# Attention over graph edges as one flat loop over chunk-block pairs, with buffers by pair

## The diff under test

The attention's loops over chunks and blocks become one loop over pairs, unrolled by two. Each engine that needs it steps chunk, block and block end in registers after every pair (class Pair). One-hots, first-half messages, score tiles and the PSUM sum are doubled and alternate by pair. TensorE turns and spreads the next pair between the halves of this one's 16 sums. SyncE now loads each chunk's indices by DMA, signals that rows have landed, releases buffers, and copies a fixed number of list entries per chunk (class Runs). The number of pairs is computed ahead, in VectorE's first five operations of the step before. In the second layer, each unit's four gathers are counted on two semaphores instead of one. The diff, cut to its core:

```diff
+            ch.link(dve.tensor_copy(span_f[:, :, :], c.spans[0:1, 0:2 * z.NB].rearrange("o (s c) -> o s c", c=2)))
+            ch.link(dve.tensor_tensor(many[:, :], span_f[:, :, 1], span_f[:, :, 0], ALU.subtract))
+            ch.link(dve.tensor_reduce(total[:, :], many[:, :], AX.X, ALU.add))
+            ch.link(dve.tensor_scalar(c.couples[:, :], total[:, :], -1.0, None, ALU.add))
+            ch.link(dve.tensor_scalar(c.couples[:, :], c.couples[:, :], 1, None, ALU.arith_shift_right))
...
+class Pair:
+    def __init__(self, eng, c):
+        self.eng, self.c = eng, c
+        name = lambda n: eng.alloc_register(f"{c.phase}_{n}")
+        self.sc, self.b, self.hi, self.last = name("chunk"), name("block"), name("block_end"), name("last")
+        lo, hi = load_span(eng, c, 0)
+        eng.reg_mov(self.sc, 0)
+        eng.reg_mov(self.b, lo)
+        eng.reg_mov(self.hi, hi)
+    def chunk(self):
+        return self.eng.snap(self.sc, min_val=0, max_val=self.c.z.NB + 1)
+    def block(self):
+        return self.eng.snap(self.b, min_val=0, max_val=self.c.z.T - 1)
+    def step(self):
+        eng, shift = self.eng, self.c.z.T.bit_length()
+        lo, hi = load_span(eng, self.c, self.chunk() + 1)
+        eng.reg_mov(self.last, ((eng.snap(self.b) + ((1 << shift) + 1) - eng.snap(self.hi)) >> shift) & 1)
+        last = eng.snap(self.last)
+        eng.reg_mov(self.b, (eng.snap(self.b) + 1) * (1 - last) + lo * last)
+        eng.reg_mov(self.hi, eng.snap(self.hi) * (1 - last) + hi * last)
+        eng.reg_add(self.sc, self.sc, self.last)
+class Runs:
+    def __init__(self, sp, c, src_units, src_runs, listed, start=0):
+        z = c.z
+        name = lambda n: sp.alloc_register(f"{c.phase}_{n}")
+        self.sp, self.c, self.src_units, self.src_runs, self.listed, self.start = sp, c, src_units, src_runs, listed, start
+        self.n, self.e, self.hi, self.r, self.last, self.quota = (
+            name("listed_block"), name("unit"), name("unit_end"), name("entries"), name("unit_last"), name("quota"))
+        rounds = sp.value_load(c.rounds[0:1, 0:1], min_val=1, max_val=z.T * z.NE // z.SL + 1)
+        shift = 16
+        sp.reg_mov(self.quota, ((rounds * z.SL + 2 * z.SL + z.NB) * -(-(1 << shift) // z.NB)) >> shift)
+        sp.reg_mov(self.n, 0)
+        sp.reg_mov(self.r, 0)
+        self.load()
+    def load(self):
+        z, sp = self.c.z, self.sp
+        quarter = (z.T - 1) // 4
+        n = sp.snap(self.n, min_val=0, max_val=z.T - 1)
+        lo, hi = load_run(sp, self.c, sp.snap(((n & 3) + 1) * quarter - (n >> 2), min_val=0, max_val=z.T - 1))
+        sp.reg_mov(self.e, lo)
+        sp.reg_mov(self.hi, hi)
+    def some(self):
+        z, sp = self.c.z, self.sp
+        shift, wrap = z.NE.bit_length(), z.T.bit_length()
+        quarter = (z.T - 1) // 4
+        with sp.Fori(0, sp.snap(self.quota)):
+            sp.dma_start(self.src_runs[ds(sp.snap(self.r, min_val=0, max_val=self.src_runs.shape[0] - 1), 1), :],
+                         self.src_units[ds(sp.snap(self.e, min_val=0, max_val=z.NE - 1), 1), :]).then_inc(self.listed, 16)
+            sp.reg_add(self.r, self.r, 1)
+            sp.reg_mov(self.last, ((sp.snap(self.e) + ((1 << shift) + 1) - sp.snap(self.hi)) >> shift) & 1)
+            last = sp.snap(self.last)
+            sp.reg_mov(self.n, sp.snap(self.n) + last)
+            sp.reg_mov(self.n, sp.snap(self.n) * (1 - (((sp.snap(self.n) + ((1 << wrap) - z.T)) >> wrap) & 1)))
+            n = sp.snap(self.n, min_val=0, max_val=z.T - 1)
+            lo, hi = load_run(sp, self.c, sp.snap(((n & 3) + 1) * quarter - (n >> 2), min_val=0, max_val=z.T - 1))
+            sp.reg_mov(self.e, (sp.snap(self.e) + 1) * (1 - last) + lo * last)
+            sp.reg_mov(self.hi, hi)
+    def wait(self):
+        self.sp.wait_ge(self.listed, after(self.sp.snap(self.r) * 16 + self.start))
+        alone(self.c, self.sp)
+def couples_of(eng, c):
+    return eng.value_load(c.couples[0:1, 0:1], min_val=c.z.NB // 2 - 1, max_val=c.z.NB * c.z.T // 2)
...
-            r = sp.alloc_register(f"{c.phase}_entries")
-            sp.reg_mov(r, 0)
-            def list_block(b):
-                lo, hi = load_run(sp, c, b)
-                with sp.Fori(lo, hi) as e:
-                    sp.dma_start(src_runs[ds(sp.snap(r, min_val=0, max_val=T * z.NE - 1), 1), :],
-                                 src_units[ds(e, 1), :]).then_inc(run_st, 16)
-                    sp.reg_add(r, r, 1)
-            NQ = (T - 1) // 4
-            with sp.Fori(0, NQ) as it:
-                for j in range(4):
-                    list_block(NQ * (j + 1) - it)
-            list_block(0)
-            sp.dma_start(src_runs[ds(sp.snap(r, min_val=0, max_val=T * z.NE), 2 * z.SL), :],
-                         src_units[0:2 * z.SL, :]).then_inc(run_st, 16)
-            sp.wait_ge(run_st, after((sp.snap(r) + 1) * 16))
-            alone(c, sp)
+            with unless_wide(c, sp):
+                def load(sc, u):
+                    sp.dma_start(idx[u][:, :], c.src_all[:, ds(sc * K, K)]).then_inc(idx_in[u], 16)
+                for u in range(NR):
+                    load(u, u)
+                sp.sem_inc(rows_free, NR - 1)
+                runs = Runs(sp, c, src_units, src_runs, run_st)
+                r = sp.alloc_register(f"{c.phase}_pairs")
+                sp.reg_mov(r, 0)
+                wide = sp.alloc_register(f"{c.phase}_span")
+                with sp.Fori(0, z.NB // NR) as i:
+                    for u in range(NR):
+                        sc = NR * i + u
+                        sp.wait_ge(gathered[u], (i + 1) * 16 * K)
+                        alone(c, sp)
+                        sp.sem_inc(rows_in, 1)
+                        load(sc + NR, u)
+                        sp.wait_ge(msg_ready, after(sp.snap(r) * 2))
+                        alone(c, sp)
+                        sp.wait_ge(last_msg_ready, after(sp.snap(r) * 2))
+                        sp.sem_inc(rows_free, 1)
+                        lo, hi = load_span(sp, c, sc)
+                        sp.reg_mov(wide, (hi - lo) & ((1 << T.bit_length()) - 1))
+                        sp.reg_add(r, r, wide)
+                        runs.some()
+                sp.sem_inc(rows_in, 2)
+                for u in range(NR):
+                    sp.wait_ge(idx_in[u], after(16 * (z.NB // NR + 1)))
+                runs.wait()
...
+                less = couples_of(act, c)
+                at = Pair(act, c)
+                buf = act.alloc_register(f"{c.phase}_buffer")
+                def hold():
+                    act.reg_mov(buf, at.chunk() & (NR - 1))
+                    return act.snap(buf, min_val=0, max_val=NR - 1)
+                def scores(p, u):
+                    act.wait_ge(rows_in, after(at.chunk() + 1))
+                    act.activation(fb[p][:, :, :, :], c.factors[:, ds(at.block(), 1), :, :], ACT.Copy)
+                    act.activation(ab[p][:, :, :, 0, :], rows[:, ds(u, 1), :, D:], ACT.Exp, bias=c.less_top[:, 0:1])
+                    act.activation(ab[p][:, :, :, 1, :], rows[:, ds(u, 1), :, D:], ACT.Exp, bias=c.less_top[:, 1:2],
+                                   scale=NEG_SLOPE).then_inc(ab_ready, 1)
+                def multiply(t, p, h, u):
+                    act.wait_ge(w_ready, after(8 * t + 4 * h + 3))
+                    for n in range(H):
+                        last = act.activation(msg[p][h][:, KV:KV + 1, n, 0:HD], rows[:, ds(u, 1), h * HK + KV, n * HD:(n + 1) * HD],
+                                              ACT.Copy, scale=msg[p][h][:, KV, n, HD:])
+                    last.then_inc(last_msg_ready, 1)
+                hold()
+                scores(0, act.snap(buf, min_val=0, max_val=NR - 1))
+                old = act.alloc_register(f"{c.phase}_old_buffer")
+                with act.Fori(0, less + 1) as i:
+                    for p in range(2):
+                        t = 2 * i + p
+                        for h in range(2):
+                            act.wait_ge(turned, after(2 * t + h + 1))
+                            act.activation(oht[h][:, :], tp[h][:, :], ACT.Copy).then_inc(oht_ready, 1)
+                        act.reg_mov(old, buf)
+                        u = act.snap(old, min_val=0, max_val=NR - 1)
+                        multiply(t, p, 0, u)
+                        at.step()
+                        scores(1 - p, hold())
+                        multiply(t, p, 1, u)
...
+                def main(t, p, ahead):
+                    pe.wait_ge(acc_added, after(t + 1))
+                    for k in range(HK):
+                        last = add(t, p, 0, k)
+                    last.then_inc(main_done, 1)
+                    if ahead:
+                        turn(t + 1, 1 - p)
+                    for k in range(HK // 2):
+                        add(t, p, 1, k)
+                    if ahead:
+                        spread_factors(t + 1, 1 - p)
+                    for k in range(HK // 2, HK):
+                        last = add(t, p, 1, k)
```

(197 more changed lines are left out.)

51 lines of the change are left out of this document (2 added, 49 removed).

## The computation

```
# layer 0, attention: N=6250, H=4, D=64
e = leaky_relu((s_src + p_src)[src] + (s_dst + p_dst)[dst], 0.2)
ex = exp(e - segment_max(e, dst)[dst])
a = ex / segment_sum(ex, dst)[dst]
out = segment_sum(ft[src] * a[:, :, None], dst)
...
# layer 1, sums
agg = segment_sum((x @ M)[src], dst)
```

## The kernel as it stood

| | us |
|---|---|
| time, median of three runs | 5460.71 (5457.54 to 5464.03) |
| the profiled execution's own time | 5458.94 |
| its span | 5457.2 |
| TensorE, busy | 3932.0 (72%) |
| GpSimd, busy | 3434.5 (63%) |
| VectorE, busy | 2287.5 (42%) |
| ScalarE, busy | 1628.3 (30%) |
| first attention gather issued at | 234.4 |
| last attention gather issued at | 2327.6 |

### One profiled run, no edit

How to read it: one execution, slowest core, us unless ns; L and a number is a source line. 1 busy time by engine, 2 the same in 40 slices (tenths; PEclk the granted TensorE clock), 3 DMA queues, 4 the chain that set the end, 5 groups by cost and what they waited for, 6 DMA issues and landing times. The chain is left out here.

```text
span 5457.2 us, 86592 instructions
## 1 busy us (share of the span) xinstructions
PE 3932.0 (72%) x17861; PEld 2626.5 (48%) x17951; DVE 2287.5 (42%) x5853; ACT 1628.3 (30%) x4163; POOL 3434.5 (63%) x3577
## 2 busy tenths in 40 slices
PE   3466667667666666743899537999898987886867
PEld 2354555555555555532566414555555544453434
DVE  3455555666666666665222512333232322222211
ACT  1133444444444444443232501222121211120112
POOL 0277777777666666616222167777777777777774
PEclk8678888898988889865999778999999998897978
DMA  2244443333333333313322665555555555555553
GB/s 81 66 109 108 108 108 106 106 106 106 96 94 93 93 89 90 87 25 112 102 91 85 208 205 158 161 161 160 161 157 160 160 161 161 155 162 158 159 159 107
DMA packets 372892, 678.44 MB, mean 124 GB/s; under 512 B 157982, under 2 KB 225677, under 8 KB 372711
## 3 DMA queue, kind: packets, MB, share of 16 engines
q0 software_dynamic: 201152, 594.94, 39.0%
q1 hardware_dynamic: 136046, 50.25, 3.7%
q10 hardware_dynamic: 35641, 32.63, 1.9%
HBM read 616.23 MB, written 62.24 MB: 124 GB/s over the span
## 5 line engine op out<-in xcount | busy, mean ns | idle before, releaser
L1832 POOL DMA_INDIRECT sums_and_experts_rows<-rows_sums,sums_and_experts_idx x1760 | 1719.4, 977 | 590.1 <-issue 562.3
L567 POOL DMA_INDIRECT attend_bounded_rows<-rows_attention,attend_bounded_idx x1568 | 1483.7, 946 | 836.2 <-issue 608.6
L787 PE MATMUL attend_bounded_accp<-attend_bounded_msg,attend_bounded_oh 128*128 128x260 f32 x3904 | 1152.9, 460 | 346.5 <-DVE attend_bounded_msg L849 346.5
L787 PEld LDWEIGHTS attend_bounded_accp<-attend_bounded_msg,attend_bounded_oh 128*128 128x128 f32 x3904 | 887.8, 233 | 536.0 <-issue 363.4
L1881 PE MATMUL sums_and_experts_accp<-sums_and_experts_rows,sums_and_experts_oh 128*128 x1709 | 658.1, 423 | 341.3 <-SPq L1848 280.3
L2020 ACT ACTIVATE sums_and_experts_hid<-sums_and_experts_up,all_aff 128x512 f32<-128x512 f32 (+1 forms) x416 | 311.3, 752 | 1058.3 <-PE sums_and_experts_up L1922 563.3
L746 ACT ACTIVATE attend_bounded_msg<-attend_bounded_rows,attend_bounded_msg 128x64 f32<-128x64 f32 x1952 | 519.2, 337 | 287.6 <-DVE attend_bounded_msg L846 282.6
L1882 PE MATMUL sums_and_experts_accp<-sums_and_experts_rows,sums_and_experts_oh 128*128 x1752 | 525.3, 300 | 75.0 <-SPq L1848 72.9
L1881 PEld LDWEIGHTS sums_and_experts_accp<-sums_and_experts_rows,sums_and_experts_oh 128*128 x1752 | 183.6, 105 | 704.1 <-issue 572.5
L849 DVE TENSOR_TENSOR attend_bounded_msg<-attend_bounded_rows,attend_bounded_weight 128x768 f32<-128x768 f32 x488 | 465.4, 954 | 16.9
L741 ACT ACTIVATE attend_bounded_oht<-attend_bounded_tp 128x512 bf16<-128x512 bf16 x488 | 280.7, 594 | 613.6 <-PE attend_bounded_tp L769 608.1
(11 more groups left out here) (261 smaller groups left out, 3890.8 us busy)
## 6 DMA issues: line engine op xcount, KB each, us to landing
sums_and_experts_rows<-rows_sums,sums_and_experts_idx POOLq DMA_INDIRECT x1760, 3.1
attend_bounded_rows<-rows_attention,attend_bounded_idx POOLq DMA_INDIRECT x1568
experts_gelu_rows<-slot_rows SPq DMA_DIRECT2D x28, 516.0 KB, 3.8
collect_y<-results POOLq DMA_DIRECT2D x14, 896.0 KB, 7.3
rows_sums<-collect_thirds SPq DMA_DIRECT2D x7, 1344.0 KB, 5.2
src_runs<-src_units SPq DMA_DIRECT2D x438, 2.0 KB
sums_and_experts_own<-turned_rows ACTq DMA_DIRECT2D x53, 128.0 KB, 2.9
rows_attention<-project_rows SPq DMA_DIRECT2D x7, 910.0 KB, 4.2
```

What stands on the lines that cost most here:

```text
L567: pool.indirect_dma_start(rows[u][:, k, :], None, tab, bass.IndirectOffsetOnAxis(ap=idx[u][:, k:k + 1], axis=0)).then_inc(gathered[u][k * ...
L787: last = pe.matmul(accp[:, 0:H * A], oh[u % 2][h][:, k, :], msg[h][:, k, :, :].rearrange("p h a -> p (h a)"), start=(h == 0 and k == 0), s ...
L1832: pool.indirect_dma_start(rows[k][:, u, :], None, tab, bass.IndirectOffsetOnAxis(ap=idx[:, u, k:k + 1], axis=0)).then_inc(gathered[u], 16)
```

## Measured

New time over old: 1.1615, so slower.

The kernel took 6342.57 us (median of four, 6329.69 to 6344.23) against 5459.2 us before: a ratio of 1.1615, 95% interval 1.1601 to 1.1629, 883 us slower. The profiled execution's span was 6342.5 us, against 5457.2.

The account below looks back on a forecast made before the run. GpSimd's gathers, 9.96 us a chunk, were taken to bound the attention; of 138 us of buffer waits all but about 18 would go, from 5459.2 to 5340 us, 8 times in 10 between 5315 and 5430.

Parts of the forecast that it names:

- SyncE's handing on: In the attention stage, SyncE passing on chunks, with VectorE's register stepping, was to keep back about 18 of 138 us.
- 138 us of GpSimd's waiting: Of GpSimd's 608.6 us idle in the attention, waits for buffers, the most that the change could remove.
- the strongest way to slower: SyncE gates each chunk and copies list entries: at 11.5 us a chunk, 160 us added, 5620 us; slower had chance 0.08.
- a chunk's end with its span load: On VectorE before the change, shown as 2.43 us; cited beside the new register stepping, estimated at 1.5 us per pair.
- GpSimd's gathers, one every 1.245 us: In the attention from 700 to 1000 us, a chunk of eight costs 9.96 us; the change removes no gather.
- VectorE's register work after every pair: New stepping in the attention, estimated at 1.5 us, giving 7.0 us a pair and 10.2 us a chunk late in the stage.
- The second layer's two semaphores: Extra semaphores on the second layer's gathers should do nothing, those gathers being unchanged.

## Looking back

### Why the prediction was wrong, and where it was right

The main cause is SyncE. The change gave it three list entries to copy in every chunk, and finding the next entry costs it about 2.8 us of loads, register arithmetic and gaps each time. SyncE needed 15.2 us for a chunk on the mean of the stage (2958.6 us in 195 steps; 15.6 in one chunk followed from index load to index load), where GpSimd needs 9.96, and because it also announces a chunk's rows and returns its buffer, every engine fell in with it. With the copies kept and only the stepping left out, the kernel took 5340.8 us; with it, 6342.57. The stepping costs 1002 us, and without it the kernel was 2.2% faster than before. That run lists other entries than the second layer needs; a kernel that finds the right ones cheaply was not run.

The step that failed is the sum's sentence that SyncE's handing on, together with VectorE's stepping, would keep back about 18 of 138 us of GpSimd's waiting. It gave SyncE's list work no price. In place of the 18 us, GpSimd waited 1033.0 us for buffers that SyncE returned; with the list work left out it waited 24.2. SyncE's work per chunk was never summed either: the forecast named 11.5 us a chunk as the strongest way to slower, 5620 us, with a chance of 0.08. That mechanism was right and its size was not: 11.5 us against 15.2.

Two things were overlooked. The diff puts two loads and a chain of selects by multiplication (old * (1 - last) + new * last) where the old inner loop had one addition. And the traces had prices. The kernel before listed 438 entries in 540 us, 1.23 us each, with the bounds loaded once a block; three at that price and the 4.0 us of other duties found later would have been 7.7 us, inside GpSimd's 9.96. The nearest price for the stepping stood in the forecast itself, as the 2.43 us that a chunk's end with its span load took on VectorE, but it was used for VectorE alone. An estimate with it, though it is from another engine and another step: 3 x (1.23 + 2.43) = 11.0 us a chunk for the list work, above 9.96 before any relaying is counted.

The rest of the sum held:

- GpSimd's gathers, one every 1.245 us, were said to bound the stage, so that of GpSimd's idle time only 138 us could go. With the list work left out it issued 401 in 500 us, the stage became 121 us shorter, and the kernel took 5341.67 us; 5340 was forecast. The trace supports the mechanism and not only the number.
- VectorE's register work after every pair was put at 1.5 us, for 10.2 us a chunk late in the stage. With the list work left out, the gap before VectorE's first operation of a pair was 460.5 us over 234 times, 1.97 us. The term was too small, but it can show only at the end: after 2000 us a chunk took 10.5 us, and until then the gathers covered it.
- The second layer's two semaphores were said to do nothing: its gathers span 3150.2 to 5405.9 us before and 4034.2 to 6291.1 after, 2255.7 and 2256.9 us.

That the copies are no burden as transfers came out of the runs: the DMA engines were busy 0.41 of the time from 700 to 1000 us with the 588 copies in the loop and no stepping, 0.40 with neither. The Trainium skill, "Trainium Kernel Development and Optimization", says under "Key Constraints" that transfers issued from several engines share the same 16 DMA engines, and that spreading them "only saves the sequencer's issue time". No run here moved the copies to another engine; what the trace does show is that they cost SyncE's time and next to none of the DMA engines'.

In the changed kernel the busy times of the profile's page point nowhere: every compute engine has a smaller share of the span than before (TensorE 64% after 72%, GpSimd 54% after 63%), and SyncE, whose register instructions are not counted as busy, has no row. What gave it away were the releasers: 1033.0 us of GpSimd's and 1753.1 us of ScalarE's idle time ended by lines of SyncE.

### What to carry to other kernels

An engine that relays signals for others is on the path of all of them, so its own work per turn has to be summed like any engine's, register instructions included, and set against the period of the slowest other one. Work that was harmless while it ran freely (540 us of listing in the shadow of a 2093 us stage) becomes a bound once it is placed between two waits. Branch-free stepping in registers isn't free: an entry took SyncE 3.86 us, copy included, where a nested loop that loads its bounds once a block had taken 1.23.

### What the runs showed of the hardware that was not expected

- On SyncE a DMA of 2 KB shows 0.55 us, but with three of them left out of every chunk, SyncE's period fell from 15.6 to 12.5 us in the stretch compared, 1.0 us a copy; the kernel as a whole gained 0.78 us a copy, and SyncE began to wait for others. Address arithmetic around a copy is 0.13 us by its records; the rest is not in any record. The Trainium skill's "Perfetto Trace Analysis", section "DMA Instruction — HWDGE (DVE, Sync)", says that the profiled span is the sequencer's and that the data's movement is not in it; this fits that the copies cost SyncE time while the gathers did not notice them.
- A load of one word into a register took SyncE 253 to 282 ns, and the fused register instructions of an entry 47 to 221 ns by their form.
